# Another slot order for the attention, router and mixer steps of a decoder layer

**Profiler page.** One profiled execution on the slowest core, in us unless ns is written; L12 is line 12 of the kernel. 1 busy time (PEld: TensorE's weight loads), 2 busy tenths in 40 slices (PEclk: granted clock), 3 DMA queues, 4 the chain that ended last, 5 costly groups with the idle time before them and its releaser, 6 DMA issues.

```text
span 361.2 us, 5430 instructions
## 1 busy us (share of the span) xinstructions
PE 301.0 (83%) x1636; PEld 191.9 (53%) x1647; DVE 230.7 (64%) x706; ACT 148.8 (41%) x299; POOL 140.4 (39%) x185
## 2 busy tenths in 40 slices
PE   1574896978699978999799994697879999998994
PEld 1352463633334745535674442433268888876772
DVE  4887359773337999337966599327527456445995
ACT  3512511727183514762016620245528666642221
POOL 7304043840231205300300058700534887778551
PEclk9965556687999988999659998559989999999998
DMA  3402599405402600015200051120023220164331
GB/s 96 109 1 54 144 291 218 77 2 133 88 2 56 157 17 5 2 45 130 44 5 2 1 147 44 42 66 3 29 61 95 60 71 28 37 197 133 89 87 58
DMA packets 32088, 26.45 MB, mean 73 GB/s; under 512 B 6038, under 2 KB 29530, under 8 KB 31845
## 3 DMA queue, kind: packets, MB, share of 16 engines
q1 hardware_dynamic: 30269, 22.95, 25.8%
q0 software_dynamic: 1792, 3.17, 2.7%
HBM read 17.50 MB, written 8.93 MB: 73 GB/s over the span
## 4 chain that ended last, share of the span: by engine, by line
PE 45%; DVE 18%; POOL 12%; issue 11%; ACT 6%; DMA 6%; SPq 1%; POOLq 0%; DVEq 0%; ACTq 0%
POOL out_scr L799 5%; PE pS L1765 3%; DVE nmax_mask L1359 3%; PE pC L1806 3%; PE pS L1592 3%; PE pS L1589 3%; PE pS L1768 3%; PE pC L1803 3%; DMA q_stack<-q_scr 3%; PE pG L1532 2%; PE pT L1711 2%; PE pS L346 2%; PE pA L1733 2%; POOL sort_scr L782 2%; ACT xn L907 1%
## 5 line engine op out<-in xcount | busy, mean ns | idle before, releaser
L1359 DVE TENSOR_REDUCE nmax_mask<-pS 128x3 f32<-128x462 f32 (+1 forms) x96 | 51.3, 577 | 5.0 <-PE pS L1768 4.7
L944 ACT ACTIVATE prob<-pS 128x512 f32<-128x512 f32 x80 | 44.2, 596 | 21.5 <-PE pS L1592 10.2
L1765 PE MATMUL pS<-k_stack,q_stack 72*128 72x154 bf16 x256 | 40.0, 268 | 8.8 <-DVE nmax_mask L1359 6.3
L1768 PE MATMUL pS<-mbias,ident_bf 128*128 128x462 bf16 (+1 forms) x96 | 39.2, 409 | 0.0
L1765 PEld LDWEIGHTS pS<-k_stack,q_stack 72*128 72x128 bf16 x256 | 23.5, 114 | 25.4 <-DVE nmax_mask L1359 12.4
L799 POOL DMA_INDIRECT out_scr<-expert_y,meta x32 | 31.5, 984 | 8.9 <-issue 7.7
L782 POOL DMA_INDIRECT sort_scr<-late,pick_row x16 | 16.1, 1008 | 35.7 <-DVE pick_row L1151 31.3
L1589 PE MATMUL pS<-q_stack,k_stack 75*128 75x512 bf16 (+1 forms) x64 | 26.1, 407 | 1.9 <-issue 1.0
L1592 PE MATMUL pS<-mbiasT,ident_bf 128*128 128x512 bf16 x59 | 23.9, 405 | 0.0
L843 POOL TENSOR_TENSOR xi_lo<-late,xi_hi 128x512 fp32r<-128x512 f32 x6 | 7.5, 1275 | 40.9 <-ACT xi_hi L931 40.9
L1711 PE MATMUL pT<-ident,xn 128*128 128x128 f32 x32 | 9.8, 398 | 12.7 <-DVE xn L1293 10.2
(11 more groups left out here) (421 smaller groups left out, 786.7 us busy)
## 6 DMA issues: line engine op xcount, KB each, us to landing
q_stack<-q_scr SPq DMA_DIRECT2D x9, 384.0 KB
sort_scr<-blank SPq DMA_DIRECT2D x8, 258.0 KB, 7.9
q_stack<-sort_scr SPq DMA_DIRECT2D x8, 258.0 KB
prob<-w_scr SPq DMA_DIRECT2D x8, 256.0 KB, 3.5
q_scr<-q_parts SPq DMA_DIRECT2D x12, 128.0 KB, 2.2
ctx_in<-out_scr SPq DMA_DIRECT2D x6, 256.0 KB, 3.3
k_stack<-k_scr SPq DMA_DIRECT2D x36, 40.0 KB
res<-in_x_dram SPq DMA_DIRECT2D x4, 256.0 KB, 5.1
```

What stands on the lines that cost most here:

```text
L944: act.activation(prob[:, (NSB * b + n) % NBUF, :], score_bank("scores", b, n)[:, :], ACT.Exp).then_inc(s_exp, 1)
L1359: dve.tensor_reduce(nmax[b % 2][:, qt, hs[0]:hs[-1] + 1], score_bank("scores_max", b, n)[:, 0:len(hs) * KEYS].rearrange("p (h k) -> p h k" ...
L1765: pe.matmul(dst[:, i * KEYS:(i + 1) * KEYS], q_stack[b % 2][0:STACK, h, qt * P:(qt + 1) * P], k_stack[b % 2][0:STACK, h, 0:KEYS], start=(i ...
L1768: pe.matmul(dst[:, 0:len(hs) * KEYS].rearrange("p (h k) -> p h k", k=KEYS), ident_bf[:, :], mbias[:, qt, :].unsqueeze(1).broadcast_to([P, ...
```

**Old kernel.**

| | before |
|---|---|
| median of 3 runs | 360.12 us |
| lowest, highest | 358.74, 364.54 us |
| the profiled execution: its own time | 363.2 us |
| the profiled execution: span of the profile | 361.2 us |
| granted TensorE clock, mean | 0.865 |
| TensorE matmul busy | 301.0 us, 83% of the span |
| VectorE busy | 230.7 us, 64% |
| ScalarE busy | 148.8 us, 41% |
| GpSimd busy | 140.4 us, 39% |

**Computes.**

```python
# 1, mixer: a scan with decay 0.9 over the tokens
xi = silu(ln(x) @ Win + bin_)
h  = h * 0.9 + xt[:, :, None] * Bp          # per token
y  = einsum('bij,ji->bi', h, Cp) + Dp * xt
x  = x + (y @ Wout + bout)
# 2, cross attention: 16 heads of 8 numbers, 512 queries, 154 keys
scores = einsum('bhqd,bhkd->bhqk', query, key_) / sqrt(8)
scores = where(mask == 0, -1e9, scores)
x  = x + (softmax(scores) @ value) @ Wo.T + bo
# 3, experts: 8, top 2 by gates from 3 Sinkhorn iterations
gates = sinkhorn((ln(x) @ router_w.T + router_b) / temp)
topk_vals, topk_idx = top_k(gates, 2)
all_out = (relu(x @ wg) * (x @ wp)) @ wo    # per expert
x  = x + ln(x) + (the 2 chosen outputs, weighted by their gates and summed)
```

**Patch.** Only the slot tables change. No step is added or removed. Batch 1's maxima start at slot 155, behind batch 0's last scores (153); one of them stood at 114, within them. Batch 2 has nine maxima, instead of six, ahead of batch 1's scores, and batch 3 six, instead of nine, ahead of batch 2's. Mixer, query, key and router steps are placed anew, among them batch 0's "scores", which begin at 105 instead of 90. The order of the twelve steps of QUERY_AT is norm, transpose, two splits, product, five splits, store and fetch of the queries. That of POST_AT is transpose, two splits, out product, x2, norm statistics, norm scale (with rstd), norm, transpose, two splits, logits, residual. The last eight slots of ROUTER_AT[0] are scatters, and the four ahead of them compute where each row goes. The diff is cut to the tables that matter most.

```diff
@@ -367,41 +367,40 @@
...
-        MAX_AT = ([1, 2, 6, 25, 27, 28, 30, 33, 34, 42, 43, 51, 56, 61, 62, 64, 66, 67, 68, 69, 70, 71, 72, 73],
-              [114, 152, 154, 158, 163, 165, 166, 171, 172, 173, 183, 188, 189, 194, 196, 197, 199, 200, 201,
-              202, 203, 204, 205, 206], [211, 214, 215, 220, 221, 222, 283, 285, 287, 289, 293, 294, 295, 299,
-              300, 301, 307, 308, 311, 312, 313, 316, 319, 320], [321, 324, 327, 331, 334, 336, 338, 340, 344,
-              394, 398, 400, 402, 406, 407, 409, 412, 415, 416, 417, 418, 420, 421, 424])
+        MAX_AT = ([1, 2, 3, 26, 28, 29, 32, 33, 41, 42, 45, 50, 56, 58, 59, 63, 64, 67, 69, 70, 73, 76, 78, 79],
+              [155, 157, 161, 163, 164, 167, 168, 169, 173, 176, 177, 178, 184, 185, 186, 188, 189, 190, 191,
+              192, 193, 194, 195, 196], [199, 200, 204, 209, 210, 215, 218, 223, 224, 286, 288, 290, 292, 294,
+              297, 298, 299, 303, 304, 305, 311, 312, 313, 315], [321, 322, 323, 329, 332, 335, 392, 393, 397,
+              399, 400, 405, 406, 407, 411, 413, 414, 415, 417, 420, 421, 422, 424, 428])
...
-        EARLY_AT = ([74, 75, 77], [], [], [])
-        SCORES_AT = ([90, 91, 92, 93, 97, 115, 116, 118, 120, 121, 123, 124, 130, 132, 136, 137, 138, 143, 146, 148],
-              [233, 234, 235, 241, 242, 244, 245, 252, 254, 256, 259, 267, 269, 271, 273, 274, 275, 278, 279,
-              281], [346, 347, 349, 350, 352, 354, 355, 360, 362, 365, 366, 367, 373, 374, 376, 377, 379, 383,
-              385, 388], [439, 441, 443, 449, 451, 453, 455, 463, 465, 471, 472, 473, 480, 483, 484, 485, 486,
-              492, 494, 495])
-        HINGE_AT = ([76, 79, 88], [208, 216, 212], [322, 328, 325], [426, 429, 431])
-        LAST_AT = ([155, 159, 164, 162], [286, 288, 291, 292], [399, 395, 401, 397])
-        POST_AT = ([167, 168, 170, 176, 180, 181, 184, 227, 231, 232, 236, 240, 230], [296, 297, 298, 302, 304,
-              305, 309, 310, 314, 317, 318, 323, 315], [403, 404, 405, 410, 411, 414, 419, 423, 425, 427, 430,
-              432, 428])
-        QUERY_AT = ([35, 36, 38, 41, 44, 47, 50, 55, 82, 83, 53, 87], [128, 131, 135, 139, 141, 144, 149, 151, 153,
-              156, 160, 175], [248, 249, 251, 255, 258, 260, 262, 264, 265, 268, 263, 290])
-        KEY_AT = ([0, 4, 5, 10, 19, 23, 84], [63, 59, 60, 65, 78, 105, 150], [190, 185, 187, 195, 193, 198, 284])
...
-        MIX_AT = ([7, 14, 11, 29, 24, 26, 31, 39], [32, 37, 40, 80, 89, 81, 94, 95, 96, 85, 86, 98, 100, 101, 103,
-              104, 109, 107, 111, 108, 112, 113, 117, 119, 122, 125, 127], [157, 161, 169, 174, 177, 178, 191,
-              186, 192, 207, 210, 209, 217, 213, 219, 218, 223, 225, 226, 224, 228, 229, 237, 238, 239, 243,
-              247])
...
-        ROUTER_AT = ([326, 329, 330, 332, 333, 339, 335, 341, 337, 342, 345, 343, 348, 351, 353, 356, 358, 361, 364,
-              370, 371, 381, 384, 387, 392, 393, 391, 396, 408, 413, 422, 433, 435, 444], [434, 436, 437, 438,
-              440, 442, 445, 446, 447, 448, 450, 452, 454, 456, 459, 460, 461, 464, 467, 469, 475, 478, 481,
-              487, 489, 493, 490, 497, 500, 501])
...
+        EARLY_AT = ([80, 81, 83], [], [], [])
+        SCORES_AT = ([105, 106, 107, 109, 111, 113, 114, 120, 122, 126, 127, 128, 133, 136, 138, 141, 143, 150, 151,
+              153], [233, 234, 235, 241, 243, 245, 247, 251, 253, 257, 258, 259, 265, 269, 270, 272, 274, 281,
+              282, 284], [336, 337, 340, 344, 345, 347, 349, 354, 356, 359, 361, 363, 369, 370, 372, 374, 375,
+              380, 382, 385], [447, 450, 452, 454, 456, 458, 461, 466, 471, 472, 473, 476, 482, 484, 486, 488,
+              489, 495, 496, 498])
+        HINGE_AT = ([82, 94, 98], [198, 206, 207], [317, 325, 326], [429, 432, 434])
+        LAST_AT = ([159, 162, 165, 166], [289, 291, 295, 296], [394, 390, 398, 396])
+        POST_AT = ([171, 174, 175, 179, 181, 183, 187, 227, 231, 232, 236, 239, 230], [300, 301, 302, 306, 308,
+              310, 314, 316, 324, 319, 320, 327, 318], [401, 402, 404, 408, 410, 412, 416, 419, 423, 425, 427,
+              430, 426])
+        QUERY_AT = ([34, 35, 37, 40, 43, 44, 49, 55, 66, 68, 53, 92], [118, 121, 125, 129, 131, 134, 137, 142, 144,
+              146, 140, 156], [256, 260, 262, 263, 266, 268, 273, 276, 278, 279, 275, 293])
+        KEY_AT = ([0, 6, 7, 14, 17, 24, 84], [75, 77, 88, 89, 93, 101, 160], [212, 219, 222, 237, 238, 242, 287])
...
+        MIX_AT = ([5, 9, 11, 27, 21, 25, 30, 38], [31, 36, 39, 57, 62, 65, 71, 72, 74, 85, 86, 87, 90, 91, 99, 95,
+              97, 100, 102, 96, 103, 104, 108, 110, 112, 115, 117], [147, 148, 158, 170, 172, 197, 205, 201,
+              202, 203, 208, 211, 213, 214, 217, 216, 220, 221, 226, 225, 228, 229, 240, 244, 246, 249, 252])
...
+        ROUTER_AT = ([328, 330, 331, 333, 334, 338, 339, 341, 342, 343, 346, 348, 351, 352, 355, 358, 362, 364, 366,
+              367, 373, 377, 381, 384, 387, 389, 388, 395, 403, 409, 418, 431, 439, 446], [433, 435, 436, 437,
+              438, 440, 441, 442, 443, 444, 445, 448, 449, 451, 453, 455, 457, 460, 462, 464, 468, 474, 478,
+              479, 487, 490, 485, 493, 500, 501])
...
```

More of the change, by code:

```diff
@@ L387, in build_decoder @@
-        QUERY_AT = ([35, 36, 38, 41, 44, 47, 50, 55, 82, 83, 53, 87], [128, 131, 135, 139, 141, 144, 149, 151, 153,
-              156, 160, 175], [248, 249, 251, 255, 258, 260, 262, 264, 265, 268, 263, 290])
-        KEY_AT = ([0, 4, 5, 10, 19, 23, 84], [63, 59, 60, 65, 78, 105, 150], [190, 185, 187, 195, 193, 198, 284])
-        VALUE_AT = ([12, 22], [179, 182], [303, 306])
-        MIX_AT = ([7, 14, 11, 29, 24, 26, 31, 39], [32, 37, 40, 80, 89, 81, 94, 95, 96, 85, 86, 98, 100, 101, 103,
-              104, 109, 107, 111, 108, 112, 113, 117, 119, 122, 125, 127], [157, 161, 169, 174, 177, 178, 191,
-              186, 192, 207, 210, 209, 217, 213, 219, 218, 223, 225, 226, 224, 228, 229, 237, 238, 239, 243,
-              247])
@@ L395, in build_decoder @@
-        GROUP_AT = ([99, 102, 106, 110, 126, 129, 133, 134, 140, 142, 145, 147], [246, 250, 253, 257, 261, 266, 270,
-              272, 276, 277, 280, 282], [357, 359, 363, 368, 369, 372, 375, 378, 380, 382, 386, 390], [457,
-              462, 466, 479, 474, 476, 482, 496, 488, 491, 498, 499])
-        ROUTER_AT = ([326, 329, 330, 332, 333, 339, 335, 341, 337, 342, 345, 343, 348, 351, 353, 356, 358, 361, 364,
-              370, 371, 381, 384, 387, 392, 393, 391, 396, 408, 413, 422, 433, 435, 444], [434, 436, 437, 438,
-              440, 442, 445, 446, 447, 448, 450, 452, 454, 456, 459, 460, 461, 464, 467, 469, 475, 478, 481,
-              487, 489, 493, 490, 497, 500, 501])
@@ L402, in build_decoder @@
-        EXPERTS_AT = [3, 45, 46, 48, 49, 52, 54, 57, 58]
-        FILL_AT = [9, 13, 15, 16, 17, 18, 20, 21]
-        ROWS_AT = [389, 458, 468, 470, 477]
+        MAX_AT = ([1, 2, 3, 26, 28, 29, 32, 33, 41, 42, 45, 50, 56, 58, 59, 63, 64, 67, 69, 70, 73, 76, 78, 79],
[4 rows of a table added]
+        SORT_AT = [8]
+        EARLY_AT = ([80, 81, 83], [], [], [])
+        SCORES_AT = ([105, 106, 107, 109, 111, 113, 114, 120, 122, 126, 127, 128, 133, 136, 138, 141, 143, 150, 151,
[4 rows of a table added]
+        HINGE_AT = ([82, 94, 98], [198, 206, 207], [317, 325, 326], [429, 432, 434])
@@ new lines, in build_decoder @@
+        KEY_AT = ([0, 6, 7, 14, 17, 24, 84], [75, 77, 88, 89, 93, 101, 160], [212, 219, 222, 237, 238, 242, 287])
+        VALUE_AT = ([15, 23], [180, 182], [307, 309])
+        MIX_AT = ([5, 9, 11, 27, 21, 25, 30, 38], [31, 36, 39, 57, 62, 65, 71, 72, 74, 85, 86, 87, 90, 91, 99, 95,
+              97, 100, 102, 96, 103, 104, 108, 110, 112, 115, 117], [147, 148, 158, 170, 172, 197, 205, 201,
+              202, 203, 208, 211, 213, 214, 217, 216, 220, 221, 226, 225, 228, 229, 240, 244, 246, 249, 252])
@@ new lines, in build_decoder @@
+        GROUP_AT = ([116, 119, 123, 124, 130, 132, 135, 139, 145, 149, 152, 154], [248, 250, 254, 255, 261, 264,
+              267, 271, 277, 280, 283, 285], [350, 353, 357, 360, 365, 368, 371, 378, 376, 379, 383, 391],
+              [463, 465, 470, 475, 477, 480, 483, 492, 491, 494, 497, 499])
+        ROUTER_AT = ([328, 330, 331, 333, 334, 338, 339, 341, 342, 343, 346, 348, 351, 352, 355, 358, 362, 364, 366,
+              367, 373, 377, 381, 384, 387, 389, 388, 395, 403, 409, 418, 431, 439, 446], [433, 435, 436, 437,
+              438, 440, 441, 442, 443, 444, 445, 448, 449, 451, 453, 455, 457, 460, 462, 464, 468, 474, 478,
+              479, 487, 490, 485, 493, 500, 501])
@@ L405, in build_decoder @@
+        EXPERTS_AT = [4, 46, 47, 48, 51, 52, 54, 60, 61]
+        FILL_AT = [10, 12, 13, 16, 18, 19, 20, 22]
+        ROWS_AT = [386, 459, 467, 469, 481]
         SPLIT_WO_AT = [6, 9, 9, 13]
```

**Predicted.** TensorE was taken to bound the attention, so an order wins only where it idles or gets a higher clock. 360.1 - 2.1 - 2.3 + 2.2 = 357.9 us, with 0.5 us of new waits 358.4, range 351 to 366.

**Outcome.** Faster: a run takes 2.8% less time than it did.

| | before | after |
|---|---|---|
| median of 12 runs | 362.58 us | 357.19 us |
| lowest, highest | 358.74, 367.86 us | 349.26, 361.19 us |
| profiled execution: its time, its span | 363.2, 361.2 us | 356.3, 354.5 us |
| TensorE, VectorE busy | 301.0, 230.7 us | 294.5, 231.5 us |
| granted clock of the profiled execution | 0.865 | 0.879 |

The changed kernel is faster: the ratio is 0.9723, with a 95% interval of 0.9656 to 0.979. This ratio compares the quickest group of runs of each kernel, which in the changed kernel is two of twelve; the two medians give 357.19 / 362.58 = 0.985, and the means of the twelve runs 356.5 / 363.2 = 0.982.

The account below looks back on a forecast made before the run.

Parts of the forecast that it names:

- The queries' DMA: Batch 1's first unit of maxima, moved behind batch 0's scores, finds its queries there and saves TensorE's longest wait: minus 2.1 us.
- Three units of maxima into the idle gap: Three of batch 3's units go from ahead of batch 2's scores to a stretch idling 8.2 us: minus 2.3 us.
- The norm ahead of the maxima: Batch 2's norm waits for rstd; four more reductions then lie before batch 3's split of the maxima: plus 2.2 us.
- this pair of terms: Batch 3's three moved units, minus 2.3 us, and batch 2's norm ahead of reductions, plus 2.2 us, taken to cancel.
- plus 0.5 us of new waits: Moved routers and mixers give new small waits, some 0.5 us, taking the sum from 357.9 to 358.4 us.
- the way to a loss: Batch 3's gap gets longer waits and a low clock over more scores: 368 us; slower by over 2%, chance 0.10.

**Why the forecast held, and which of its steps did not.**

The forecast said 358.4 us, in 351 to 366, most likely within 2% of before, with a chance of 0.15 for more. Measured were 357.19 us as the median of twelve runs and a ratio of 0.9723 (0.985 by the two medians, 0.982 by the means). The direction was right and the size too small. That the time itself came out within 1.2 us is luck in part: the sum started from 360.1 us, the median of three runs, where twelve gave 362.58, and took 1.7 us off, where the medians differ by 5.4. Of its three terms one held only as a wait, one was refuted, and one was near in size and missed what it paid for.

**The main cause.** The changed order is an estimated 5 to 6 us faster at an equal clock, in two parts, and some 2 us more go with fewer microseconds at TensorE's low clock (87.7 against 95.5 us a run, at 0.29 us each). The larger part is early, in the order of batch 0's scores and of what stands among them. The new order up to the end of those scores alone took 358.36 us in the median where the kernel before took 363.6 (ratio 0.9925, 0.9873 to 0.9977), and the new order up to just ahead of them took 364.86. In their profiles batch 0's last exponential starts at 107.1 and 110.6 us, with 41.0 us at the low level ahead of it in both. The smaller part is late, behind batch 1's scores: of two kernels that differ only there, the one with the new order took 357.3 us at equal clock and the other 359.6, and the stretch from batch 2's last exponential to batch 3's is 47.9 us in the changed kernel and 49.3 before, with the same time at the low level. In it TensorE no longer idles in batch 3's exponentials.

**The queries' DMA, forecast at minus 2.1 us.** The step was that a unit which waits 2.1 us for a DMA needs only be placed later. Moved alone, it brought nothing (ratio 1.0039, 0.9992 to 1.0086): TensorE then waited 2.4 us for the copy of batch 0's rows of maxima. Both DMAs stood in SyncE's queue behind the last splits of batch 1's queries. The change also moves these splits, from slots 82 and 83 to 66 and 68, which the forecast had not seen in the diff. With them moved alone, the rows' copy starts at 80.7 us instead of 88.0 and both waits are gone; the median fell from 364.63 to 359.72 us, though by the ratio of 0.9974 (0.9924 to 1.0025) the gain isn't certain. Nor do other runs bear it out: with everything ahead of batch 0's scores in the new order, these splits included, nothing was gained (364.86 us). The unit's place may still count for another reason, since put back among the scores of the changed kernel, where it doesn't wait for a DMA, it gave 359.36 us instead of 357.19 (359.6 instead of 356.9 at equal clock). The wait was real and its cause was two steps further back; that its 2.1 us are part of the gain isn't shown.

**Three units of maxima into the idle gap, forecast at minus 2.3 us.** The step was that work moved from a stretch where TensorE is full to one where it idles comes for free. Alone it made the kernel slower by 5.4 us in the mean (ratio 1.0223) when the units stood ahead of batch 2's last weighing, since they hold back TensorE's queue for PSUM banks that VectorE frees late, and brought nothing behind it (ratio 1.0074, 1.0004 to 1.0143). In the gap the chain of before runs over VectorE and GpSimd, and the units bring VectorE 0.54 us each. The price of 0.39 + 0.39 us a unit was also that of a stretch at the low clock. In the changed kernel the weighing stands at slot 394 with two units of the gap ahead of it, as before.

**The norm ahead of the maxima, forecast at plus 2.2 us.** Measured it is 1.2 us: from batch 2's rstd to the last split of batch 3's maxima it is 5.0 us before (220.9 to 225.9) and 6.2 after (216.1 to 222.3). The four reductions are of two heads and follow one another at 0.39 us, not at the 0.54 of three heads. But it also puts the logits of batch 2 ahead of the maxima's transpose, and these let the last router run on TensorE while the rows' DMA is under way and not among the exponentials. With the new order of batch 3's scores and router, but the norm and logits where they were, the exponentials took 21.2 instead of 24.8 us and the wait for the first of them 12.9 instead of 9.8, for no gain (ratio 1.0002). With both, the two stretches took 30.4 us instead of 34.6, of which 2.8 us are paid in the stretch ahead of them (17.5 instead of 14.7). That the logits are what was lacking is read from the order of the steps; no run moved them alone. By that reading a term that was booked as a pure loss buys a part of the late gain, and by calling this pair of terms cancelled the forecast left the late part at zero.

**What the forecast left out.** The moved mixers and routers stood in it only as plus 0.5 us of new waits, while the order among batch 0's scores, of which batch 2's mixer is a part, made the larger part of the gain. The granted clock entered it only as the way to a loss. It goes with the largest differences between two runs of one kernel: of 87 runs of the kernel before, the 17 with a mean clock below 0.86 averaged 368.2 us and the 25 above 0.88 averaged 360.2.

Open: which of the moves among batch 0's scores makes the early gain (the unit, the earlier start of what follows batch 2's mixer, or the later first weighing), how much of the late gain is the logits', and whether the new order itself causes the higher mean clock.

**What to carry to other kernels.**

When engines run fixed queues, follow a wait back through the queue that issues its producer, SyncE's too, to the first step that is late for a reason; moving the waiting instruction alone shows the next wait of the same cause. Before you move work into an idle stretch, ask which engine sets the length of that stretch, and what in the same queue would stand behind the moved work. Price a step by what it lets start, not only by what it delays, and with runs that differ by 10 us compare profiles stretch by stretch only where the time at the low clock is alike, and between landmarks that the change doesn't move against each other. A kernel spliced from two orders can hold an arrangement that neither has: look at its seam before you read its time.

**What the runs showed of the hardware.**

The placing of the low clock varies between runs of one order. The kernel before and the one with three units moved behind the weighing have the same steps up to slot 337; up to 75 us one profile has the low level from 17.7 to 21.1, 24.5 to 55.3 and 58.7 to 68.9 us, the other from 25.2 to 42.3, 45.7 to 49.1 and 55.9 to 66.2 us. The last of batch 0's maxima is at 75.1 and at 72.7 us, 2.4 us apart for the same instructions.

A unit of maxima takes TensorE half as long at the full clock as at the low one. In the chain of the kernel before, its three products take 0.39 us and the mask's matmul 0.39 at 186.39 us, within a low stretch (174.7 to 188.4). In that of the kernel with three units ahead of the weighing, the products take 0.20 us at 222.3 us, at full clock:

```profile
222.32 0.20 PE pS L1766 x3
```

The durations that the profile gives for single matmuls overlap and don't show this: a product of 128x154 is given 0.23 us at the full level and 0.33 at the low (means of the kernel before up to 206 us).

The Trainium skill, page "PSUM — Partial Sum Buffer", section "Engine vs sequencer instructions", says that matmuls start and complete in program order and that VectorE's queue is strictly first in, first out. The weighing that could have started behind the last exponential and started 5.4 us behind it, with matmuls in front of it that waited for VectorE, agrees with that.
